# Decay attention: factored decay off the diagonal blocks, table products on the diagonal blocks only

## The chip, the cores and the metric

The kernel runs on one core of a Trainium2 chip, in one launch. The metric is the device time of that core in microseconds (us): the median of the timed runs. TensorE is called PE, its weight loads PEld, VectorE DVE, ScalarE ACT, GpSimd POOL and SyncE SP; SP does nothing here but wait and issue DMAs.

## The reference, cut to what matters

The model has two layers on 16 sequences of 512 tokens and 128 channels. One of its eight stages, "decay" (`_L0_attn_b_ref`), has 16 heads of 8 channels. Its logits are the usual product plus a bias: an incidence of two normalised "lines" of 6 numbers per token and head, times a power of the head's decay that grows with the distance of query and key.

```python
std_logits = jnp.einsum('bhqd,bhkd->bhqk', q, k) * scale
incidence = jnp.einsum('bqhp,bkhp->bhqk', read_lines, J_write)   # 6 numbers a line
weights = decays[:, None, None] ** diffs_pos[None] * past[None]  # diffs = q - k, past = diffs > 0
bias = incidence * weights[None] * bias_scale[None, :, None, None]
logits = jnp.where(causal_mask[None, None], -jnp.inf, std_logits + bias)
out = jnp.einsum('bhqk,bhkd->bqhd', jax.nn.softmax(logits, axis=-1), v)
```

## The kernel before, in words

Eight stages follow one another, with the activations in SBUF. Only the stage `decay_attention` (line 1388) is touched. It takes the 16 sequences one by one; six of them are written out in a loop body (`LOOP = 6`). Within a sequence 32 units run, `u` = 0 to 31. A unit is one head and one of two pairs of key blocks of 128: pair 0 is blocks 0 and 3, pair 1 is blocks 1 and 2. Against the queries at or behind them a pair has 512 + 128 or 384 + 256 columns, 640 in each case. Four units of a pair make a quad, and a group `g` of four heads takes eight units.

Each unit goes through these steps, and `schedule` (line 1573) writes their order out by hand for every engine:

- `I` (line 1990): PE multiplies the write lines (`kin`) with the read lines (rows 48 to 95 of the stack `qst`) into one of three PSUM slots.
- On DVE (line 2499) the slot is multiplied by the table `dtab` of the head's decay powers, 640 columns in two instructions (line 2506).
- `S` (line 2002): PE waits for that product (`biased`), adds the plain product `kst` by `qst` (line 2013) and the causal mask of the two diagonal blocks (line 2019).
- ACT takes the exponential of the 640 columns (line 2172), and frees the slot.
- `PV` (line 2022): PE multiplies with the values, twice in each quad, one unit and two units behind the quad's last.

In program order PE does `S u`, `I u+2`, then what the plan (line 1559) puts at `u`. The plan spreads the preparation of the next sequence over the units: projections at 3, 4 and 6 to 9, lines and their norms on POOL at 5 and 9, `ROOT` 13 and 15, `EXT` on POOL 16, `SIZE` on POOL 17, `PEAK` 22, `BOUND` 24. It also puts there the end of the last sequence (`TURN_Z` 16, `Y` 23) and the turning and splitting of four operands: `TURN_QK` at 12, 14 (queries, keys), 19, 21 (read lines, write lines), each followed one unit later by `MID`. Such a split turns a float32 operand of 512 columns into three bfloat16 parts: ACT casts the high part (line 2146), DVE subtracts it (line 2463), ACT casts the middle part (line 2155), DVE subtracts again (line 2472). Transposes and their results share one PSUM bank, `bench`.

The parts then go to DRAM and come back stacked, all by SP (`STACK`, line 1834). SP's queue for a sequence is: 6 writes (line 1844) of the parts of queries and keys; their stacks for groups 0 and 1, six DMAs each (lines 1790, 1796, 1801, 1803); 6 writes of the parts of the lines; their stacks for groups 0 and 1, five DMAs each; then groups 2 and 3, 11 DMAs each. That is 12 writes and 44 loads. The first `I` of a sequence waits until all 11 DMAs of group 0 have landed:

```python
if step == "I":
    if kp == 0 and j == 0:
        pe.wait_ge(stacked[g], (b + 1) * STACKED)
```

Between two sequences every engine reads a flag (`GUARD`) that says whether the logits need a shift; for the first sequence of this input they do.

## Time and profile before

| | us |
|---|---|
| median of 3 runs | 5953.36 (5951.99 to 5954.42) |
| the profiled execution | 5930.34 |
| its span, first to last instruction | 5928.5 |
| exponentials of the decay stage, first to last start | 1270.4 to 2107.5 |
| their count | 512 (16 sequences of 32) |

All times below are from the profiled execution, counted from the start of its span. Rows of the timeline name an engine, a line of the kernel, the output and the inputs, and in brackets the idle time before it with what ended it. A row with "x2" holds two instructions that follow one another. SPq is SP's queue: its duration is what the instruction that issues a DMA takes on SP, not the transfer.

### The profile page before, as it was taken

What the parts mean: (1) busy time and instruction counts of PE and PEld (TensorE: products, weight loads), DVE (VectorE), ACT (ScalarE), POOL (GpSimd) and SP (SyncE); (2) the same over time, 40 slices, a digit from 0 to 9 for tenths busy, and PEclk for the clock granted to TensorE, in tenths of its full rate; (3) what the DMA queues carried; (4) which work ended last, traced back from release to release, by engine and by line L of the source; (5) the groups of instructions that cost most, each with busy time, mean ns of one, the idle gap of its engine ahead of it and who ended that gap; (6) DMA issues with size and microseconds to landing.
All of it is one profiled execution on the core that took longest, in us unless ns stands there. A gap on an engine that the chain in (4) does not pass through costs nothing. (4 is left out here: it accounts for less than half of the span.)

```text
span 5928.5 us, 94059 instructions
## 1 busy us (share of the span) xinstructions
PE 4897.1 (83%) x29836; PEld 2487.4 (42%) x29836; DVE 3556.2 (60%) x7234; ACT 3414.8 (58%) x5486; POOL 1341.8 (23%) x1388
## 2 busy tenths in 40 slices
PE   6999678568988858848888758799999999999767
PEld 2222278524444428832222246334334334333345
DVE  5334453477777774337777761566766666666561
ACT  6999634425555543427888712565665666666413
POOL 1111035424434304532323035100000000000037
PEclk9999879779999978979999876899999999999868
DMA  3222121213323321132222222200000000000123
GB/s 81 64 64 64 40 55 39 65 57 92 90 84 96 94 50 40 39 87 50 57 57 65 55 60 46 49 1 0 0 0 0 0 0 0 0 0 0 38 60 52
DMA packets 227984, 265.41 MB, mean 45 GB/s; under 512 B 36842, under 2 KB 194378, under 8 KB 221320
## 3 DMA queue, kind: packets, MB, share of 16 engines
q1 hardware_dynamic: 184276, 194.85, 12.5%
q0 software_dynamic: 43392, 66.57, 6.3%
q8 instruction: 170, 2.79, 0.2%
q14 instruction: 146, 1.20, 0.1%
HBM read 163.86 MB, written 96.65 MB: 44 GB/s over the span
## 5 line engine op out<-in xcount | busy, mean ns | idle before, releaser
L3901 ACT ACTIVATE prob_wide<-slot_wide 128x1024 f32<-128x1024 f32 x512 | 494.0, 1016 | 149.7 <-PE slot_wide L3787 149.7
L2172 ACT ACTIVATE prob_decay<-slot_decay 128x640 f32<-128x640 f32 x512 | 359.0, 706 | 341.6 <-PE slot_decay L2019 340.6
L996 ACT ACTIVATE prob_rms<-slot_rms 128x1024 f32<-128x1024 f32 x512 | 503.6, 1088 | 54.1 <-PE slot_rms L839 51.9
L2506 DVE TENSOR_TENSOR slot_decay<-slot_decay,dtab_decay 128x512 f32<-128x512 f32 (+3 forms) x1024 | 454.2, 494 | 127.2 <-PE slot_decay L1998 100.8
L996 ACT ACTIVATE prob_relative<-slot_relative 128x1024 f32<-128x1024 f32 x512 | 498.0, 1046 | 50.2 <-PE slot_relative L839 48.6
L3787 PE MATMUL slot_wide<-qT_wide,kT_wide 64*128 64x512 f32 x2048 | 508.8, 615 | 2.7 <-ACT prob_wide L3901 2.7
L3258 POOL DMA_INDIRECT xg_choice_b<-xn_rows_choice_b,ids_choice_b x64 | 61.2, 956 | 1986.2 <-DVE ids_choice_b L3524 1967.3
L1361 DVE TENSOR_TENSOR prob_relative<-prob_relative,rtab_relative 128x1024 f32<-128x1024 f32 (+1 forms) x256 | 395.0, 1548 | 132.7 <-ACT prob_relative L996 124.6
L3800 PE MATMUL obank_wide<-prob_wide,v_wide 128*64 128x512 f32 x2048 | 467.7, 598 | 1.8 <-DVE zT_wide L3972 1.8
L3958 DVE TENSOR_TENSOR sums_wide<-sums_wide,prob_wide 128x1024 f32<-128x1024 f32 x256 | 313.6, 1225 | 31.3 <-ACT prob_wide L3901 2.8
L3874 ACT ACTIVATE rinv_wide<-rbank_wide 128x512 f32<-128x512 f32 x128 | 76.5, 597 | 409.4 <-PE rbank_wide L3811 409.4
L863 PE MATMUL obank_relative<-prob_relative,vaug_relative 128*32 128x512 f32 x2048 | 276.8, 613 | 39.5 <-DVE prob_relative L1361 37.9
L3787 PEld LDWEIGHTS slot_wide<-qT_wide,kT_wide 64*128 64x128 f32 x2048 | 176.1, 186 | 286.8 <-issue 281.7
L3748 PE MATMUL bench_wide<-wT_wide,xnT_wide 128*128 128x512 f32 x492 | 250.4, 630 | 39.1 <-ACT sq_wide L3853 19.6
L863 PE MATMUL obank_rms<-prob_rms,vaug_rms 128*32 128x512 f32 x2048 | 272.6, 604 | 2.6 <-ACT osb_rms L1005 1.9
L3800 PEld LDWEIGHTS obank_wide<-prob_wide,v_wide 128*64 128x64 f32 x2048 | 135.8, 136 | 318.0 <-issue 315.4
L3958 DVE TENSOR_TENSOR sums_wide<-prob_wide 128x1024 f32<-128x1024 f32 x128 | 156.9, 1225 | 171.1 <-ACT prob_wide L3901 171.1
L2013 PE MATMUL slot_decay<-qst_decay,kst_decay 128*128 128x512 bf16 (+3 forms) x1024 | 226.1, 303 | 35.9 <-DVE slot_decay L2506 34.2
L1998 PE MATMUL slot_decay<-qst_decay,kin_decay 128*128 128x512 bf16 (+3 forms) x1024 | 225.0, 302 | 28.6 <-ACT prob_decay L2172 13.8
L3969 DVE TENSOR_TENSOR rfix_wide<-rbank_wide,rinv_wide 128x512 f32<-128x512 f32 x128 | 88.6, 692 | 247.4 <-ACT rinv_wide L3876 247.4
L839 PE MATMUL slot_rms<-qst_rms,kst_rms 64*128 64x512 bf16 x1024 | 194.1, 387 | 33.6 <-DMA kst_rms<-scratch_rms 26.7
L839 PE MATMUL slot_relative<-qst_relative,kst_relative 64*128 64x512 bf16 x1024 | 193.4, 392 | 22.9 <-issue 17.6
(849 smaller groups left out, 10380.3 us busy)
## 6 DMA issues: line engine op xcount, KB each, us to landing
scratch_decay<-parts_decay SPq DMA_DIRECT2D x192, 128.0 KB, 2.4
qst_decay<-scratch_decay SPq DMA_DIRECT2D x128, 128.0 KB
scratch_rms<-parts_rms SPq DMA_DIRECT2D x96, 128.0 KB, 2.4
kst_rms<-scratch_rms POOLq DMA_DIRECT2D x96, 128.0 KB, 5.4
kst_decay<-scratch_decay SPq DMA_DIRECT2D x192, 64.0 KB
kin_decay<-scratch_decay SPq DMA_DIRECT2D x192, 64.0 KB
scratch_relative<-parts_relative SPq DMA_DIRECT2D x96, 128.0 KB, 2.4
kst_relative<-scratch_relative POOLq DMA_DIRECT2D x96, 128.0 KB, 6.1
```

What stands on the lines that cost most here:

```text
L839: last = nc.tensor.matmul(slot[:, u % 3, k * S:k * S + m], kst[half_rows(k), buffer[0], pair, kb * P:(kb + 1) * P], qst[half_rows(k), buff ...
L863: last = nc.tensor.matmul(obank[32 * j:32 * j + 32, c0:c1], vaug[:, vp, kb, head(g, j), :], prob[:, Q % 2, j, at + c0 - q0:at + c1 - q0], ...
L996: nc.scalar.activation(prob[:, Q % 2, p:G:2, at:at + m], slot[:, u % 3].rearrange("p (k c) -> p k c", k=2)[:, :, 0:m], ACT.Exp).then_inc(e ...
L1361: last = nc.vector.tensor_tensor(v, v, of_group(rtab, g)[:, :, :, c0:c0 + (hi - lo) * P], ALU.mult)
L2013: last = nc.tensor.matmul(slot[:, u % 3, at:at + m], kst[:, h, kb * P:(kb + 1) * P], qst[:, h, q0:S], start=not decay, stop=not decay, ski ...
L2172: nc.scalar.activation(prob[:, Q % 2, j, 0:c1 - c0], slot[:, u % 3, c0:c1], ACT.Exp).then_inc(exp_done, 1)
L2506: last = nc.vector.tensor_tensor(sl, sl, dtab[:, h, 0:m], ALU.mult)
L3748: nc.tensor.matmul(qk_bank(b, 4 * t + j), xnT[:, t * P:(t + 1) * P], wT[:, j // 2, (j % 2) * S:(j % 2 + 1) * S], start=True, stop=True).th ...
L3787: last = nc.tensor.matmul(slot[:, u % 2, hh * S:(hh + 1) * S], kT[r, Q, kb * P:(kb + 1) * P], qT[r, Q, :], start=True, stop=True)
L3800: nc.tensor.matmul(obank[W * hh:W * hh + W, :], v[:, kb, (2 * Q + hh) * W:(2 * Q + hh + 1) * W], prob[:, Q % 2, kb, hh * S:(hh + 1) * S], ...
L3901: nc.scalar.activation(prob[:, Q % 2, u % 4, :], slot[:, u % 2, :], ACT.Exp).then_inc(exp_done, 1)
L3958: add = nc.vector.tensor_tensor(sums[:, Q % 2, :], first, prob[:, Q % 2, i + 1, :], ALU.add)
```

## The change

The power of the decay between query q and key k is split where q lies in a later block than k: decay^(q-k) is a power that depends only on q's distance from the end of k's block (`qfade`) times one that depends only on k's distance to that end (`kfade`). These factors are put on the read lines (three stretches of 384, 256 and 128 columns, 768 in all, one for each key block) and on the write lines (512 columns). The two results are split into three bfloat16 parts as well, written to DRAM and stacked: the read lines into a stack of their own (`qfar`), the write lines into rows of `kst`. `kin` goes away; the unfaded write lines lie in `kst` too, and the unfaded read lines in a new stack `qin`.

- `I` has three matmuls for pair 0 and four for pair 1 (before: two); the columns are 640 as before.
- DVE multiplies only the two diagonal blocks by the table, 256 columns in one instruction, in place of 640 in two.
- Four steps are new: `FADE` 0 and 1 at units 20 and 22, `FADE_MID` at 21 and 23, each a cast on ACT and a subtraction on DVE.
- Lines are stacked with 6 numbers for a head, before with 8 (two were zero).
- `SIZE` moves from unit 17 to unit 11, as the faded read lines lie where the queries and keys lay.
- SP issues 6 more writes and 5 more loads for each group: 18 writes and 64 loads.

The rest of the diff takes out branches for other stages. Its core:

```diff
-                          root=(13, 15), lnexp=14, ext=16, size=17,
+                          root=(13, 15), lnexp=14, ext=16, size=11,
-                          peak=22, bound=24, o=(18, 25, 30), lag=2,
+                          peak=22, bound=24, fade=(20, 22), o=(18, 25, 30), lag=2,
...
+                for i, u in enumerate(at["fade"]):
+                    put(u, "FADE", i)
+                    put(u + 1, "FADE_MID", i)
...
+                def stack_far(g):
+                    heads = slice(G * g, G * g + G)
+                    r1 = FR + 4 * LC
+                    src = far_scr[0][0:2 * LC, heads, :].unsqueeze(1).to_broadcast([2 * LC, 2, G, QV])
+                    sp.dma_start(qfar[FR:r1, heads, :], src).then_inc(stacked[g], 16)
+                    for x in range(2):
+                        src = far_scr[1][:, heads, :].rearrange("(d j) h t -> d j h t", j=3)[:, 1:3]
+                        sp.dma_start(kst[FR + 2 * LC * x:FR + 2 * LC * (x + 1), heads, :], src
+                                     ).then_inc(stacked[g], 16)
+                    for st, rows_of in ((qfar, far_by_part[0]), (kst, far_by_part[1])):
+                        src = rows_of[0:3:2, :, heads, :].rearrange("a d h t -> d a h t")
+                        sp.dma_start(st[r1:r1 + 2 * LC, heads, :], src).then_inc(stacked[g], 16)
...
+                        for i in range(2):
+                            sp.wait_ge(faded_split, at["faded", i])
+                            for j in range(3):
+                                sp.dma_start(far_by_part[i][j].rearrange("d h t -> h d t"),
+                                             farts[0:LR, j, 0:QV] if i == 0 else farts[0:LR, j, QV:QV + S]
+                                             ).then_inc(far_written[i], 16)
+                        for i in range(2):
+                            sp.wait_ge(far_written[i], at["written"])
+                        for g in range(NG):
+                            if g >= 2:
+                                for l in range(NL):
+                                    for side in range(2):
+                                        if l == 0 and side == 0 and not at_start(b, -1):
+                                            sp.wait_ge(s_filled, at["used", g])
+                                        stack(g, l, side)
+                            stack_far(g)
...
                         for kb in blocks(kp):
                             q0, at, m = span(kb)
+                            if m > P:
+                                nc.tensor.matmul(
+                                    slot[:, u % 3, at + P:at + m], kst[:, h, kb * P:(kb + 1) * P],
+                                    qfar[:, h, QF[kb]:QF[kb] + m - P], start=True, stop=False, skip_group_check=True)
                             last = nc.tensor.matmul(
-                                slot[:, u % 3, at:at + m], kin[:, h, kb * P:(kb + 1) * P],
-                                qst[:, h, q0:S], start=True, stop=False, skip_group_check=True)
+                                slot[:, u % 3, at:at + P], kst[:, h, kb * P:(kb + 1) * P],
+                                qin[:, h, q0:q0 + P], start=m == P, stop=False, skip_group_check=True)
...
                     if step == "TURN_QK":
                         dve.wait_ge(hi_ready, n * PARTS + (i + 1))
+                        if i == 2:
+                            dve.wait_ge(sums_ready, n + 1)
+                            for kb in range(3):
+                                m = KV - kb * P
+                                nc.vector.tensor_tensor(far_value(0)[:, QF[kb]:QF[kb] + m],
+                                                        turned(b, i)[:, (kb + 1) * P:S], qfade[0:LR, 0:m], ALU.mult)
+                        if i == 3:
+                            nc.vector.tensor_tensor(
+                                far_value(1).rearrange("p (b k) -> p b k", k=P),
+                                turned(b, i).rearrange("p (b k) -> p b k", k=P),
+                                kfade[0:LR].unsqueeze(1).to_broadcast([LR, TPB, P]), ALU.mult)
                         nc.vector.tensor_tensor(rest[0:P if i < 2 else LR], turned(b, i), part(i, 0), ALU.subtract
                                                 ).then_inc(turn_drained, 1)
...
                     if step == "I":
-                        for kb in blocks(kp):
-                            q0, at, m = span(kb)
-                            sl = slot[:, u % 3, at:at + m]
-                            last = nc.vector.tensor_tensor(sl, sl, dtab[:, h, 0:m], ALU.mult)
-                        last.then_inc(biased, 1)
+                        own = slot[:, u % 3, at:at + 2 * step].rearrange("p (a c) -> p a c", a=2)[:, :, 0:P]
+                        nc.vector.tensor_tensor(own, own, dtab[:, h, :].unsqueeze(1).to_broadcast([P, 2, P]), ALU.mult
+                                                ).then_inc(biased, 1)
```

## Rows read from the trace of the kernel before

**Rows 1.** The page: busy time by engine, over the whole kernel

```profile
PE 4897.1 (83%) x29836; PEld 2487.4 (42%) x29836; DVE 3556.2 (60%) x7234; ACT 3414.8 (58%) x5486; POOL 1341.8 (23%) x1388
```

**Rows 2.** Window, us, busy of PE, PEld, DVE, ACT, POOL, PEclk, DMA share, GB/s

```profile
1330.00:1700.00 370.00, 328.54 (x2720) 173.10 (x2712) 282.18 (x686) 212.10 (x343) 152.31 (x196) 0.99 0.31 91
```

**Rows 3.** PE timeline of one sequence: `S` of units 18 and 19

```profile
1614.88 0.45 PE L2013 MATMUL slot_decay<-qst_decay,kst_decay 128*128 128x512 bf16 x2 [1.31 <-DVE slot_decay L2506]
...
1616.70 0.43 PE L2013 MATMUL slot_decay<-qst_decay,kst_decay 128*128 128x512 bf16 x2
```

**Rows 4.** Groups by form, 1380 to 1900: busy us, mean ns, idle before

```profile
L2506 DVE TENSOR_TENSOR slot_decay<-slot_decay,dtab_decay 128x512 f32<-128x512 f32 x156 | 108.8, 697 | 30.5 <-PE slot_decay L1998 17.1 <-issue 6.5
L2506 DVE TENSOR_TENSOR slot_decay<-slot_decay,dtab_decay 128x384 f32<-128x384 f32 x154 | 87.1, 565 | 45.0 <-PE slot_decay L1998 38.6
L2506 DVE TENSOR_TENSOR slot_decay<-slot_decay,dtab_decay 128x256 f32<-128x256 f32 x154 | 65.1, 423 | 0.0
L2506 DVE TENSOR_TENSOR slot_decay<-slot_decay,dtab_decay 128x128 f32<-128x128 f32 x156 | 45.2, 290 | 0.0
L2155 ACT CAST parts_decay<-lines_decay 128x512 bf16<-128x512 f32 x40 | 24.8, 620 | 6.8 <-DVE lines_decay L2463 5.6
```

**Rows 5.** Timeline of the same sequence: DVE at units 19 and 22, PE's BOUND

```profile
1618.92 0.69 DVE L2463 TENSOR_TENSOR lines_decay<-bench_decay,parts_decay 128x512 f32<-128x512 f32 x1 [0.46 <-ACT parts_decay L2146]
...
1623.82 0.94 DVE L2472 TENSOR_TENSOR parts_decay<-lines_decay,parts_decay 128x512 bf16<-128x512 f32 x1
...
1626.51 0.60 PE L1929 MATMUL bench_decay<-ident_decay,sizes_decay 128*1 128x128 f32 x4 [1.56 <-DVE X L2538]
```

**Rows 6.** POOL timeline of the same sequence: EXT at unit 16

```profile
1613.28 1.67 POOL L2262 TENSOR_TENSOR ext_decay<-L_decay,ss_decay 128x96 f32<-128x96 f32 x4 [8.68 <-DVE ss_decay L2403]
```

**Rows 7.** SP's queue in the same sequence: start, us on SP, line, DMAs

```profile
1621.01 0.44 SPq L1803 DMA_DIRECT2D qst_decay<-no_shift_decay  x1
...
1623.57 3.88 SPq L1844 DMA_DIRECT2D scratch_decay<-parts_decay  x6
1628.25 0.59 SPq L1790 DMA_DIRECT2D qst_decay<-scratch_decay  x1
...
1630.91 1.35 SPq L1796 DMA_DIRECT2D kin_decay<-scratch_decay  x2
1632.30 0.64 SPq L1801 DMA_DIRECT2D kin_decay<-scratch_decay  x1
```

**Rows 8.** DMA issues of one sequence: KB each, median us to landing

```profile
scratch_decay<-parts_decay SPq DMA_DIRECT2D x12, 128.0 KB, 2.6
```

**Rows 9.** An earlier sequence: last DMA of group 0, then PE's first matmul

```profile
1316.24 0.65 SPq L1801 DMA_DIRECT2D kin_decay<-scratch_decay  x1
...
1318.92 0.71 PE L1998 MATMUL slot_decay<-qst_decay,kin_decay 128*128 128x512 bf16 x4 [0.67 <-DMA kin_decay<-scratch_decay]
```

**Rows 10.** PE timeline: first matmuls of three sequences, and `S` of unit 31

```profile
1529.70 0.43 PE L1998 MATMUL slot_decay<-qst_decay,kin_decay 128*128 128x512 bf16 x2
...
1582.70 0.43 PE L1998 MATMUL slot_decay<-qst_decay,kin_decay 128*128 128x512 bf16 x2
...
1635.31 0.44 PE L2013 MATMUL slot_decay<-qst_decay,kst_decay 128*128 128x384 bf16 x2
...
1639.59 0.66 PE L1998 MATMUL slot_decay<-qst_decay,kin_decay 128*128 128x512 bf16 x3 [3.74 <-issue]
```

**Rows 11.** PE timeline: `S` of units 0 and 2, in two sequences

```profile
1584.94 0.45 PE L2013 MATMUL slot_decay<-qst_decay,kst_decay 128*128 128x512 bf16 x2 [0.84 <-DVE slot_decay L2506]
...
1588.03 0.43 PE L2013 MATMUL slot_decay<-qst_decay,kst_decay 128*128 128x512 bf16 x2
...
1643.55 0.71 PE L2013 MATMUL slot_decay<-qst_decay,kst_decay 128*128 128x512 bf16 x2 [3.24 <-DVE slot_decay L2506]
...
1648.00 0.43 PE L2013 MATMUL slot_decay<-qst_decay,kst_decay 128*128 128x512 bf16 x2
```

**Rows 12.** Windows as in rows 2, after the loop's seam

```profile
1645.00:1647.00 2.00, 2.00 (x15) 0.68 (x12) 1.57 (x4) 1.00 (x2) 0.00 (x0) 0.50 0.43 131
```

## What the change does to the time, predicted from these rows

> **What bounds the kernel now.** I read the page first. PE is the busiest engine of the whole kernel, DVE the next [rows 1]. Then I asked the windows for a calm stretch of the stage: PE is busy 89% of it, DVE 76%, ACT 57%, at a granted clock of 0.99 [rows 2]. So PE is nearest to being the limit, and DVE a close second. What decides is which of them comes last at each unit, and that is read from the timeline of one sequence, from its first `I` at 1582.70 on.
>
> Most units are PE's own work in a row, and the product is long done. Unit 18 is such a unit: `S` at 1614.88, then `I`, PV, a turn, and the next `S` 1.8 us later, with no wait [rows 3]. But `S` of unit 18 itself waited 1.31 us for the table product, as `ROOT` 1 and a `MID` stood before it on DVE. So only a few units hang on DVE, and relief of DVE is worth only what those units wait.
>
> **The table product.** By the forms, 640 columns cost 697 + 290 or 565 + 423 ns, 0.99 us a unit; 256 columns in one instruction should cost the 423 ns of that form [rows 4]. (The new one reads two strips of 128 with a repeated table; 423 ns is the nearest row, 290 + 290 the other bound.) DVE is relieved of 0.56 us a unit, 290 us over 512 units. On the path that is worth, in each sequence: 0.45 us at its start, where `S 0` waits for the first product; 0.9 us up to unit 18, from shorter products in the queue behind `ROOT` 1; 1.0 us at unit 24, where PE's `BOUND` waits 1.56 us for an addition behind two products on DVE [rows 5]. In all 2.4 us.
>
> **The new matmuls.** Columns stay 640; three or four pieces in place of two. Two pieces of 640 columns take 0.43 to 0.45 us on PE at full clock [rows 3]. No row has them in three or four pieces. Columns set the time of a stream, so I count nothing; an estimate of 0.05 us a unit (26 us in all) is the other bound, and nothing makes them cheaper.
>
> **The split of the faded lines, on DVE and ACT.** Products with `qfade` (384, 256, 128 columns): 565 + 423 + 290 ns, about 1.0 us as neighbours overlap by some 0.1 us. With `kfade` (512): 0.6 us. Subtractions: 512 columns take 0.69 us [rows 5], 768 then 0.95; two of each, 3.3 us. DVE gets 4.9 us more, all in units 19 to 23. On ACT two casts of 512 at 0.62 [rows 4] and two of 768, estimated at 0.86 from 620 ns for 512: 3.0 us, in front of exponentials. Laid out in program order from the cast of the read lines (now done at 1618.9, where DVE starts on its result; then at 1618.0, as unit 18 comes 0.9 us earlier): products 1.0, subtraction 0.6, product of unit 22 0.35, MID 2 0.6, FADE 0 0.9, unit 23 0.35, `kfade` 0.6, subtraction 0.6, FADE_MID 0 0.9, unit 24 0.35, PEAK 0.25, MID 3 0.7, and 0.8 for casts that DVE must wait for: 8.0 us. MID 3 ends at 1626.0. Before it ended at 1624.76 [rows 5]. With the 0.45 us from the start of the sequence off, the last part of the write lines is ready 42.8 us after the sequence's first `I`; before, 42.1. FADE 1 and FADE_MID 1 (0.65 each) and the cast between them come before Y and BOUND, so unit 25 comes some 2.2 us later than before, with the relief of units 18 and 24 already in it.
>
> **SIZE moved to unit 11.** On POOL it goes between the norms and EXT. POOL idles 8.68 us there, waiting for DVE's `ROOT` 1 [rows 6]; SIZE is four operations that I put at 5 us, so it is hidden.
>
> **SP's queue.** This is where I expect the time to go. Issuing a DMA holds SP for 0.59 to 0.68 us; six writes take 3.88 us. Size hardly matters: a load of 3 rows takes 0.44 us, of 16 rows 0.64 to 0.68 [rows 7]. Before, 12 writes and 44 loads at 0.65 hold SP for some 36 us; now there are 18 and 64, some 53 us. What sets the end of a sequence is the chain from MID 3 to the landing of group 0's last DMA, on which the next sequence's first `I` waits. Before: MID 3 at 1624.76, group 0's last issue at 1632.30; a write lands 2.6 us after its issue starts [rows 8], and a load 2.7, read where PE did wait for one [rows 9]. So group 0 landed at 1635.0, 10.2 us after MID 3, and PE's `S 31` stood at 1635.31 [rows 10], with `I 0` free to follow at 1635.7. The chain was hidden by 0.7 us. There is no room in it.
>
> Now, after MID 3: three writes of which the last issue starts 1.3 us later, landed 2.6 after that (3.9 us); three loads of group 0 (2.0); five loads of group 1, which stand before the new writes (3.4); six new writes (3.9), landed 1.95 us after SP is done with them; five new loads of group 0 (3.4), landed 2.05 later. Sum 20.6 us. `FADE_MID` 1 ends 2.1 us after MID 3, so it holds nothing up. PE is through with its units 12 us after MID 3 (1638 in this sequence) and would idle for more than 8.
>
> The bounds of this sum: the new DMAs are of 12 and 96 rows where the rows show 16 and 128. If an issue costs 0.44 us, as that of 3 rows does, the 22 issues shrink to 9.7 us and the chain to 16. If landings take 4 us in thicker traffic (one estimate: 35% more bytes than the 91 GB/s of rows 2), it is 24.5.
>
> A rule of the Trainium skill, "DMA: Bandwidth & Descriptors", section "Why a DMA increments its semaphore by 16 and not by 1", speaks against the change too: a transfer is spread over as many DMA engines as divide the slowest dimension of both sides. By it the line loads would go over 6 engines in place of 8, and each engine would carry the same 8 KB as before for 12 rows, 12 KB for the longer ones of `qfar`. No row here shows that; by it I would add up to 1 us to the chain, and by the rows nothing.
>
> **The clock.** At the seam of the loop PE idled from about 1635.9 to 1643.55 but for two `I` at 1639.59. From `S 0` to `S 2` then took 4.45 us (1643.55 to 1648.00), in a calm sequence 3.09 (1584.94 to 1588.03) [rows 11]; the granted clock was 0.50 beside this work, where a calm stretch has 0.99 (1.2 and 2.4 GHz) [rows 12]. That is 1.4 us. With 8 us of idle before each sequence I add 1.4 us; it could be 0 to 2. The Trainium skill, "TensorE: Matmul & The Clock Gate", section "What's actually happening", says that the throttled state is the default and activity releases it, which the rows bear out.
>
> **The sum.** From `I 0` to `I 0`: 42.8 + 20.6 + 1.4 = 64.8 us; before 53.0 (1529.70 to 1582.70) [rows 10]. That is 11.8 us for each of 15 transitions, 177 us. The seam of the loop costs 3.9 us before (1582.70 to 1639.59 is 56.9) and some 3 in the next sequence, which starts late and at the low clock; both vanish in the idle time: 170. The first sequence's setup gets 5 us longer: DVE must do the four new steps with their casts (6.6 us) and the products before the statistics of all sequences; shorter tables give 3.5 back. The last sequence gains 2. Sum +173: 5930 + 173 = 6103 for a profiled execution. The median of before is 23 us above its profiled execution, so I predict **6126 us**.
>
> **Rivals.**
> - *The chain stays hidden; the new steps cost what DVE lays out.* For it: nothing but the row of 0.44 us. It needs the chain from MID 3 below 12 us. Then a sequence costs 2.2 − 0.45 more, 26 us in all: 5980.
> - *Faster.* The chain is hidden and the new steps fall between the units, as DVE has 24% idle; then the 2.4 us of relief stand alone, 36 us: 5917. It decides at the same 12 us, and at 1.6 us of DVE time in units 19 to 24. Against it: DVE has hardly any gap there.
> - *The table product sets the rate of all units.* Then 0.45 us a unit, 230 us: 5725. Against it: PE's 89%, and a unit such as the 18th, where PE never waits.
> - *SP itself is the bound.* 82 issues at 0.8 us leave no pause; a sequence then takes 67 to 70 us: 6160 to 6205. Against it: 0.68 us is the dearest issue of these rows.
>
> **How the numbers follow.** Forecast 0.76 (with its bounds 6045 to 6190), SP as the bound 0.07, chain hidden with cost 0.06, faster 0.08, rate of all units 0.03. The range 6040 to 6200 takes in the chain from 16 to 24 us and half of the fourth rival. About 0.2% (12 us) is what a measurement can tell from no change; faster 0.10, the same 0.02, slower 0.88.
>
> **What would show it.** Right: PE's first matmul of a sequence waits 7 to 10 us for a DMA into `kst` or `qfar`; the clock drops at each sequence; the exponentials of the stage run over 1000 us in place of 837; BOUND near 46 us after `I 0`; DVE's product near 0.42 us. Wrong: no wait before that matmul; issues on SP near 0.45 us; or MID 3 much later than 43 us after `I 0`, which adds one for one.

## The result, and the profile of the changed kernel

| | before | after |
|---|---|---|
| median of the runs made side by side | 5951.77 us (8 runs) | 6149.9 us (8 runs) |
| ratio, with its 95% interval | 1 | 1.0332 (1.0316 to 1.0347) |
| span of the profiled execution | 5928.5 us | 6148.7 us |
| stage of the decay attention in it | 971 us | 1164 us |
| `I 0` to `I 0`, median of 15 | 53.0 us | 65.4 us |

The kernel is 198 us slower. In the two profiled executions the stage of the change accounts for 193 us; the other stages have the same code, and what they differ by is not the change's. A stage is counted from PE's first matmul in it to PE's first matmul of the next stage. All figures of a stage or a sequence below come from such profiled executions.

The page of the kernel after, busy time by engine and two groups (what stands behind the bar is busy us, mean ns of one, idle before it and what ended that):

```profile
PE 4967.0 (81%) x30604; PEld 2585.9 (42%) x30604; DVE 3402.4 (55%) x6857; ACT 3443.5 (56%) x5551; POOL 1341.6 (22%) x1389
...
L2375 DVE TENSOR_TENSOR slot_decay<-slot_decay,dtab_decay 128x256 f32<-128x256 f32 x512 | 219.1, 431 | 359.8 <-PE slot_decay L1932 346.8
...
L1929 PE MATMUL slot_decay<-qfar_decay,kst_decay 128*128 128x384 bf16 (+2 forms) x768 | 197.6, 293 | 171.4 <-DMA kst_decay<-scratch_far_decay 129.7 <-ACT prob_decay L2079 31.3 <-DMA qst_decay<-shifts_decay 6.4
```

The table product takes 431 ns where it took 990 [rows 4], and DVE was relieved of 154 us net [rows 1]. The last row has the loss: the first matmul of a sequence waited 130 us in all for the DMA that brings faded lines into `kst`. The window that answers to [rows 2] (us, busy of PE, PEld, DVE, ACT, POOL, PEclk, DMA share, GB/s) says the same of a calm stretch: PE is busy 79% in place of 89%, at 0.89 of its clock in place of 0.99.

```profile
1330.00:1700.00 370.00, 290.80 (x2504) 172.42 (x2505) 171.88 (x419) 186.65 (x303) 126.12 (x166) 0.89 0.34 98
```

One sequence, whose `I 0` stands at 1600.76. DVE's timeline (start, us, engine, line), from MID 3 to Y:

```profile
1643.30 0.68 DVE L2352 TENSOR_TENSOR parts_decay<-lines_decay,parts_decay 96x512 bf16<-96x512 f32 x1
1644.10 0.69 DVE L2358 TENSOR_TENSOR lines_decay<-lines_decay,farts_decay 96x512 f32<-96x512 f32 x1
...
1645.47 0.69 DVE L2363 TENSOR_TENSOR farts_decay<-lines_decay,farts_decay 96x512 bf16<-96x512 f32 x1 [0.34 <-ACT farts_decay L2068]
1646.31 0.69 DVE L2406 TENSOR_TENSOR X<-X,bench_decay 128x512 f32 x1
```

The first row is MID 3. It ends at 1643.98, 43.2 us after `I 0`; `FADE_MID` 1 ends 2.2 us later. SP's queue in the same sequence (start, us on SP, line, DMAs):

```profile
1641.30 4.51 SPq L1786 DMA_DIRECT2D scratch_decay<-parts_decay  x6
1645.86 0.81 SPq L1724 DMA_DIRECT2D qin_decay<-scratch_decay  x1
...
1648.97 0.68 SPq L1732 DMA_DIRECT2D kst_decay<-scratch_decay  x1
1649.69 0.77 SPq L1724 DMA_DIRECT2D qin_decay<-scratch_decay  x1
...
1652.69 0.68 SPq L1732 DMA_DIRECT2D kst_decay<-scratch_decay  x1
1653.41 3.77 SPq L1801 DMA_DIRECT2D scratch_far_decay<-farts_decay  x6
1659.51 0.82 SPq L1741 DMA_DIRECT2D qfar_decay<-scratch_far_decay  x1
...
1662.62 0.68 SPq L1748 DMA_DIRECT2D kst_decay<-scratch_far_decay  x1
```

Read it from MID 3 down: the last writes of parts, group 0's lines, group 1's lines (from 1649.69), six writes of faded lines, 2.3 us in which SP waits for them to land, group 0's faded lines. PE's timeline of the same stretch, with its waits in brackets:

```profile
1647.14 1.01 PE L1873 MATMUL bench_decay<-ident_decay,sizes_decay 128*1 128x128 f32 x4 [3.06 <-DVE X L2406]
1648.09 0.71 PE L1942 MATMUL slot_decay<-qst_decay,kst_decay 128*128 128x512 bf16 x2
...
1658.37 0.43 PE L1942 MATMUL slot_decay<-qst_decay,kst_decay 128*128 128x384 bf16 x2
...
1666.06 0.50 PE L1929 MATMUL slot_decay<-qfar_decay,kst_decay 128*128 128x384 bf16 x1 [7.14 <-DMA kst_decay<-scratch_far_decay]
```

`S 31` starts at 1658.37, 57.6 us after `I 0`, where [rows 10] had it 52.6 us after (1635.31, from 1582.70) with the next `I 0` free to follow; now PE stands idle for 7.14 us until the last load of group 0 has landed.

### The profile page after: what moved, and what is told of

It is laid out like the page before. It is cut to its first block and busy times, and to the rows that moved or that the text cites. A ratio compares the mean times of both kernels' runs of the same rounds, so it can differ in the third digit from the quotient of the medians.

```text
span 6148.7 us, 95797 instructions
## 1 busy us (share of the span) xinstructions
PE 4967.0 (81%) x30604; PEld 2585.9 (42%) x30604; DVE 3402.4 (55%) x6857; ACT 3443.5 (56%) x5551; POOL 1341.6 (22%) x1389
## 5 line engine op out<-in xcount | busy, mean ns | idle before, releaser
L997 ACT ACTIVATE prob_rms<-slot_rms 128x1024 f32<-128x1024 f32 x512 | 503.9, 1092 | 55.5 <-PE slot_rms L840 52.9
L2375 DVE TENSOR_TENSOR slot_decay<-slot_decay,dtab_decay 128x256 f32<-128x256 f32 x512 | 219.1, 431 | 359.8 <-PE slot_decay L1932 346.8
L1929 PE MATMUL slot_decay<-qfar_decay,kst_decay 128*128 128x384 bf16 (+2 forms) x768 | 197.6, 293 | 171.4 <-DMA kst_decay<-scratch_far_decay 129.7
L1942 PE MATMUL slot_decay<-qst_decay,kst_decay 128*128 128x512 bf16 (+3 forms) x1024 | 238.5, 317 | 7.9 <-DVE slot_decay L2375 6.7
```

The source lines that it names most:

```text
L997: nc.scalar.activation(prob[:, Q % 2, p:G:2, at:at + m], slot[:, u % 3].rearrange("p (k c) -> p k c", k=2)[:, :, 0:m], ACT.Exp).then_inc(e ...
L1942: last = nc.tensor.matmul(slot[:, u % 3, at:at + m], kst[:, h, kb * P:(kb + 1) * P], qst[:, h, q0:S], start=False, stop=False, skip_group_ ...
L2375: nc.vector.tensor_tensor(own, own, dtab[:, h, :].unsqueeze(1).to_broadcast([P, 2, P]), ALU.mult).then_inc(biased, 1)
```

## The experiments

Each kernel was run beside the kernel before. The median of the kernel before itself differed by 0.4% between sets of runs (5944 to 5969 us), so ratios are what is compared, and periods (`I 0` to `I 0`, median of 15) and stage lengths of the profiled executions for the mechanism. A period parts into two: `I 0` to the end of MID 3, and from there to the next `I 0` (the chain, when PE waits for it).

| run | ratio (95%) | stage | period | to MID 3 | from MID 3 |
|---|---|---|---|---|---|
| before | 1 | 971 | 53.0 | 42.1 | 10.9 |
| after | 1.0332 (1.0316 to 1.0347) | 1164 | 65.4 | 43.2 | 22.1 |
| 1 writes first | 1.0217 (1.0166 to 1.0267) | 1097 | 60.6 | 42.9 | 17.9 |
| 2 no far DMAs | 1.0137 (1.0089 to 1.0185) | 1032 | 56.4 | 42.8 | 13.6 |
| 3 before, with DMAs | 1.0264 (1.0203 to 1.0324) | 1136 | 63.4 | 42.6 | 22.1 |
| 4 PE kept busy | 1.0305 (1.0233 to 1.0377) | 1154 | 64.7 | 42.3 | 22.3 |
| 5 small DMAs | 1.0273 (1.0245 to 1.0301) | 1121 | 63.2 | 42.1 | 21.0 |
| 6 all loads in pairs | 1.0300 (1.0269 to 1.0331) | 1146 | 64.1 | 43.3 | 20.5 |
| 7 group 0 first | 1.0148 (1.0117 to 1.0178) | 1070 | 58.2 | 43.2 | 15.0 |
| 8 moved plan | 1.0290 (1.0258 to 1.0321) | 1149 | 64.5 | 42.2 | 21.9 |
| 9 POOL writes | 1.0238 (1.0208 to 1.0268) | 1124 | 62.7 | 41.8 | 20.7 |
| 10 before, moved plan | 1.0043 (1.0026 to 1.0060) | 995 | 54.6 | 40.6 | 13.8 |
| 11 relieved | 1.0180 (1.0157 to 1.0203) | 1092 | 60.3 | 43.6 | 16.2 |
| 12 relieved, no far DMAs | 1.0043 (1.0021 to 1.0066) | 998 | 54.1 | 43.1 | 11.1 |

### 1 to 4: where the 193 us are

**1. Writes first.** Only the order on SP differs.

```diff
-for l: write parts 2l, 2l+1; load lines l of groups 0 and 1
-write far 0, far 1; wait; load group 0 far, group 1 far, groups 2 and 3
+write parts 0, 1; load lines 0 of groups 0 and 1
+write parts 2, 3, far 0, far 1
+for g: load lines 1 (2, 3: lines 0 too), then far
```

> The changed kernel; only the order of SP's DMAs differs. The last six writes of parts, then the six far writes, come ahead of all loads; then group 0's loads of lines and far lines, then groups 1, 2 and 3 whole. The count of DMAs is the same. Theory (the chain from MID 3 to the landing of group 0 sets the period, and group 1's five line loads stand in it at 0.68 to 0.75 us each, and the far writes are issued before the first landing is waited for): group 0 lands some 7 to 8.5 us earlier, at about the time when PE's units end; period from I 0 to I 0 56 to 59 us in place of 65.3, clock drop at the start of a sequence mostly gone; about 6010 to 6050 us against 6150 of the changed kernel. Weaker form of the theory (only the five loads count, 3.6 us a sequence): 6095. Rival 1 (SP's sheer number of issues is the bound: 82 at 0.65 to 0.8 us): no change, 6150. Rival 2 (the steps on DVE and ACT carry the loss): no change either.

Period 60.6, ratio 1.0217: nearer the weaker form, 4.8 us a sequence where it had 3.6 and the large form 7 to 8.5. That the same DMAs in another order give back a third of the loss shows that order on SP matters, which neither rival allows. But the large form was my miscount: all five line loads of group 0 now stand behind MID 3, where in the changed kernel part of the wait for the writes hid two of them. SP never pauses from MID 3 to its last issue for group 0 at 1634.70 (SP's queue, then PE):

```profile
1634.70 0.68 SPq L1748 DMA_DIRECT2D kst_decay<-scratch_far_decay  x1
...
1637.81 0.50 PE L1931 MATMUL slot_decay<-qfar_decay,kst_decay 128*128 128x384 bf16 x1 [5.12 <-DMA kst_decay<-scratch_far_decay]
```

The load lands 2.4 us after SP is done with it, so most of what PE waits for is issues.

**2. No far DMAs.** The six writes, the twenty loads and the waits for them are taken out.

```diff
-for i in range(2): wait faded_split; 3 writes of farts -> far_scr
-stack_far(g)
+STACKED = 16 * 11
```

> The changed kernel without the six far writes, the twenty far loads of each sequence and the waits for them; the products, splits and matmuls on far lines stay, on whatever kst and qfar hold. It leaves out bringing the faded lines into the stacks, so its time is that of the compute steps of the change alone. Theory (the queue on SP carries nearly all of the loss): chain from MID 3 about 10.5 us as before, hidden; the period falls to 53 to 56 us, of which 1.3 us is MID 3 later after I 0, and up to 2 us the low clock of units 24 and 25; 5960 to 6000 us, that is 10 to 50 above the kernel before. Rival (the new steps on DVE, ACT and PE carry half or more of the 198 us): 6050 or more. Rival (without the queue the smaller table product makes the kernel faster): 5917.

Period 56.4, stage +61 us, ratio 1.0137. The chain is hidden again, so this is the price of the compute steps alone: 3.4 us a sequence and 9.4 of setup. It is over the 10 to 50 us expected, and a third of the loss when it stands alone; by the medians it is 82 us, two fifths (the interval of the ratio reaches from 53 to 110 us). The rival's half is not ruled out by the medians alone. PE's timeline names the largest wait, and it is not one for a DMA:

```profile
1597.28 1.01 PE L1864 MATMUL bench_decay<-ident_decay,sizes_decay 128*1 128x128 f32 x4 [3.05 <-DVE X L2395]
```

**3. The kernel before, with the DMAs of the change.**

```diff
+6 writes of 96 rows of parts -> spare   # behind group 1's lines
+wait spare_written
+for each g: 5 loads of 24 or 12 rows -> idle, counted in stacked[g]
```

The spare DMAs are all of 512 columns, where those of the faded read lines in the change have 768.

> The kernel before with the DMAs of the change added and nothing else: six spare writes of 96 rows behind group 1's loads in each sequence, a wait for them, and five spare loads of 12 and 24 rows for each group, counted in the semaphore on which PE waits for the group. Nothing of the computation is left out. Theory (the queue on SP carries the loss): chain from MID 3 to group 0 about 20 to 22 us, period 63 to 65 us in place of 53, 6100 to 6150 us. Rival (the new steps on DVE and ACT carry it): within 15 us of the kernel before, 5952. In between, the share of the 198 us that shows here is SP's share.

Period 63.4, stage +165 us. The queue alone makes 85% of the loss by the stage, 80% by the ratios (61 to 98%), with DVE, ACT and PE doing what they did before; MID 3 comes 42.6 us after `I 0`, and PE waits longer than in the changed kernel, as its units end sooner:

```profile
1584.07 0.85 PE L2025 MATMUL slot_decay<-qst_decay,kin_decay 128*128 128x128 bf16 x3 [11.95 <-DMA idle_decay<-scratch_decay]
```

The two parts do not add: 165 + 61 is more than 193. What the new steps cost PE behind MID 3 lies beside the chain in the changed kernel and costs nothing there.

**4. PE kept busy.**

```diff
+if u == 0: 9 float32 matmuls of 384 columns -> slot 0   # ahead of I 0's wait
```

> The changed kernel with nine float32 matmuls of 384 columns added on PE ahead of the first I of each sequence, into a bank that I 0 overwrites; PE would idle there waiting for a DMA. Nothing of the computation changes. Theory (the idle before each sequence drops PE's clock and costs about 1.3 us, as read at the loop's seam: 4.45 against 3.09 us from S 0 to S 2): granted clock at the start of a sequence 1.0 in place of 0.5, S 0 to S 2 about 3.1 us, period 1.3 us shorter, 20 us in all: 6130 against 6150. Rival (what is won at the start is lost again, as the period is set by MID 3 and the chain, which do not hang on PE's pace in units 0 and 1): no change. If the nine matmuls last longer than the idle (they would at 0.65 us each and 7 us of idle not, at half clock they may): up to 30 us slower.

The windows from `I 0` on (columns as in rows 2), of the changed kernel and of this one:

```profile
1601.00:1604.00 3.00, 3.00 (x17) 1.79 (x16) 1.30 (x3) 0.70 (x1) 0.00 (x0) 0.50 0.35 101
```

```profile
1663.40:1666.80 3.40, 2.42 (x27) 1.49 (x28) 1.47 (x4) 1.30 (x2) 0.00 (x0) 1.00 0.34 100
```

At `I 0` of this sequence PE had been idle for 1.30 us, the added matmuls before that. In the sequence ahead the same nine were through 3.81 us before `I 0`, and the clock had fallen again:

```profile
1599.60:1603.00 3.40, 3.01 (x19) 1.97 (x20) 1.30 (x3) 0.85 (x2) 0.00 (x0) 0.58 0.36 101
```

`S 0` to `S 2` is now 3.1 us, in the changed kernel 4.1 (medians of the 15 sequences behind the first). MID 3 comes 1.0 us sooner after `I 0`, and the stage is 10.6 us shorter. So the clock's share comes out as some 1.0 us a sequence in the profiled execution, less than the 1.4 I had read at the seam. The ratios (1.0305 against 1.0332, with intervals that overlap) can't tell 11 us apart, so that the kernel as a whole gains by it is not shown.

### 5 to 7: issues or bytes

**5. Small DMAs.** As 3, with a quarter of the bytes in the spare DMAs.

```diff
-heads G*g .. G*g+G;  spare[i, 0:96] <- 512 columns
+heads G*g .. G*g+1;  spare[i, 0:96, 0:128] <- 128 columns
```

> The kernel before with the same spare DMAs as in the run that adds them to it, at the same places and with as many rows, but with a quarter of the bytes: one head of four in the loads, 128 columns of 512 in the writes. It parts the number of issues from the bytes. If the number of issues carries the loss: period 62 to 64 us as with full bytes (63.4), ratio 1.024 to 1.028. If bytes on their way carry it: period under 60, ratio under 1.02.

Period 63.2 against 63.4 with full bytes, ratio 1.0273 against 1.0264. The number of DMAs carries the loss, by their issues and by the landing that SP waits for: 150 of run 3's 165 us stay. The bytes are worth 15 us of the stage, about 1 us of the chain (21.0 for 22.1); a spare write landed 1.7 us after its issue, with full bytes 2.3 (medians of one sequence).

**6. All loads in pairs.** Each load brings two groups: 32 loads for 64, 50 DMAs a sequence for 82, the same bytes. The writes also change places: they go in DVE's order (part 2, far 0, part 3, far 1), ahead of the loads that need them.

```diff
-heads = slice(G * g, G * g + G)
+heads = slice(2 * G * g, 2 * G * g + 2 * G)      # g in 0, 1
```

> The changed kernel with the loads of two groups of heads in one DMA, so that 32 DMAs bring what 64 brought (same bytes, 18 writes as before: 50 DMAs a sequence), and the writes of MID and FADE_MID issued in the order in which DVE finishes them, ahead of all loads that need them. Theory (number of issues on SP between MID 2 and the landing of group 0 sets the period; in the run with the writes first it was 17.9 us from MID 3 to I 0, with ten loads of group 1's read lines ahead of them): SP now idles before MID 2, 22 issues at 0.69 us follow, group 0 and 1 land 14 to 15 us after MID 3; period 57 to 58 us against 60.6 there, 65.4 in the changed kernel and 56.4 without far DMAs; about 6045 us, ratio to the kernel before 1.014 to 1.018. Rival (bytes, not issues, set the chain): landing grows with the doubled size and the period stays at 60 or more, ratio 1.021.

A clear miss: 64.1, hardly less than the changed kernel, though SP's time in issues fell from 55 to 33 us a sequence. The rival's numbers came instead. SP's last issue for the pair, PE's wait, and the window between them:

```profile
1651.31 0.69 SPq L1749 DMA_DIRECT2D kst_decay<-scratch_far_decay  x1
...
1660.78 0.50 PE L1937 MATMUL slot_decay<-qfar_decay,kst_decay 128*128 128x384 bf16 x1 [8.65 <-DMA kst_decay<-scratch_far_decay]
...
1652.00:1660.70 8.70, 0.14 (x3) 0.00 (x0) 0.34 (x2) 0.70 (x1) 0.00 (x0) 0.67 0.56 130
```

SP was done at 1652.0, and the load landed 8.7 us later, in place of 2.4 in run 1, while the DMA engines were busy 56% on average. What PE waits for is on its way and no longer SP's to issue: twice as many bytes have to land before the first unit, and the next pair's loads are issued right behind. The rival holds in this arrangement, while in the changed kernel the issues set the chain (run 5). Which DMA engine is late can't be told from the trace. The Trainium skill, "DMA: Bandwidth & Descriptors", section "Why a DMA increments its semaphore by 16 and not by 1", says that such a transfer runs on the lowest-numbered engines alone; by it all the loads of 12 rows share the same six, which would make them late while the average is 56%. No run was made to part this from the bytes as such, but the last sequence of run 7 bears on it. There the loads of groups 2 and 3 still come in pairs, SP issues nothing behind them, and its last issue ends at 2172.24. PE's first matmul of unit 16, and the window between (PE's timeline, then columns as in rows 2):

```profile
2180.93 0.50 PE L1941 MATMUL slot_decay<-qfar_decay,kst_decay 128*128 128x384 bf16 x1 [6.90 <-DMA kst_decay<-scratch_far_decay]
```

```profile
2172.20:2180.90 8.70, 1.83 (x18) 0.63 (x15) 0.59 (x2) 1.41 (x2) 0.00 (x0) 0.72 0.31 77
```

Again 8.7 us, with the engines busy 31% on average, which is 5 of 16. So loads issued behind are not needed for such a landing, and the 16 engines as a whole were not full. A few engines that carry all of it would explain both; that it is these six is not shown.

**7. Group 0 first.** Pairs only where nothing waits for them (the first lines of groups 0 and 1, and all of groups 2 and 3); the lines of decay and the faded ones come for group 0 alone. Writes in DVE's order: part 2, far 0, part 3, far 1, then the loads.

> The changed kernel with paired loads only where nothing waits for them (the read and write lines of groups 0 and 1, and all of groups 2 and 3); the lines of decay and the faded lines come for group 0 alone, then for group 1. 60 DMAs a sequence. Writes in DVE's order, ahead of the loads. Theory A (SP's issues set the chain as long as each DMA is small; in the run with pairs for all, SP was done 8.7 us before the first matmul and the bytes set it): 22 issues from MID 2 on with a landing of 2.4 us: the chain from MID 3 falls to 13.5 to 15 us, PE's units end 13.2 us after MID 3; period 57 to 58.5 us against 64.1 with all in pairs; ratio to the kernel before 1.015 to 1.019. Theory B (bytes on their way set it in both): chain 17 us or more, ratio over 1.021, no better than the run with the writes first.

Theory A, with the ratio at the edge of its range: from MID 3 15.0, period 58.2, ratio 1.0148. The 15.0 us are mostly PE's own units by now, as group 0 lands about when they end. With few issues and few bytes ahead of the first unit, PE hardly waits (0.45 us in the median):

```profile
1564.58 0.68 SPq L1748 DMA_DIRECT2D kst_decay<-scratch_far_decay  x1
...
1567.74 0.33 PE L1941 MATMUL slot_decay<-qfar_decay,kst_decay 128*128 128x384 bf16 x1 [0.17 <-DMA kst_decay<-scratch_far_decay]
```

This is the fastest form of the change found with nothing left out: it gives back 55% of the loss, by the order and the grouping of DMAs alone. Of the 99 us that remain on the stage, run 2's compute part is 61. About 9 are in the last sequence, where unit 16 waits 6.90 us for the paired loads (the row in run 6). The other 30 lie in the transitions, and 21 of them are PE's waits for group 0, over 0.9 us before 7 of the 15 sequences and 5.97 us at most.

### 8 to 12: can the compute part be had for less?

**8. Moved plan.** Run 6 with the subtractions of `FADE` and `FADE_MID` on POOL, the plan drawn forward, and parts 2 and 3 written ahead of the faded ones.

```diff
-root=(13, 15), lnexp=14, ext=16, turn=(12, 14, 19, 21), z=16, bound=24, fade=(20, 22), o=(18, 25, 30)
+root=(12, 14), lnexp=13, ext=15, turn=(12, 14, 17, 19), z=21, bound=27, fade=(18, 20), o=(22, 25, 30)
```

> The kernel of paired loads, with the four subtractions of FADE and FADE_MID moved from DVE to POOL, and the plan of units moved: ROOT 12 and 14, LNEXP 13, EXT 15, TURN 2 and 3 at 17 and 19, FADE at 18 and 20, TURN_Z at 21, TURN_O 0 at 22, BOUND at 27; SP writes parts 2, 3, then the faded ones. Nothing is left out. Theory (PE's waits in units 18 to 25, 5.5 us a sequence, and the half clock behind them come from DVE's load there): MID 3 37 to 38 us after I 0; chain from it 14.5 to 16 us, as the far lines come from POOL (1.6 us for 768 columns, estimated from its 1.05 us for 512) and SP has 22 issues after MID 2; period 51.5 to 53 us, equal to before's 53.0 or a little under, with some 9 us more of setup: ratio 0.998 to 1.004. Rival (POOL and DVE slow one another, or ACT's four added casts carry the waits): period 55 or more, ratio over 1.01.

**9. POOL writes.** As 8, with the six far writes issued by POOL.

> As the run with the moved plan, but the six writes of faded lines are issued by POOL behind its own subtractions, not by SP. Theory: SP has 16 issues after MID 2 in place of 22, 4 us less; a DMA issued by POOL lands later (5.4 us after its issue for kst in the stage ahead, 2.4 us for SP's writes), but the faded lines are ready some 2 us before SP wants them; period 49.5 to 51 us, set by PE's own work; ratio to the kernel before 0.993 to 0.998. Rival (POOL's DMAs land so late that the far loads wait): chain no shorter than with SP's writes, ratio as there.

**10. The kernel before, with the moved plan alone.**

> The kernel before with the moved plan alone (ROOT 12 and 14, LNEXP 13, EXT 15, SIZE 16, TURN 2 and 3 at 17 and 19, TURN_Z at 21, TURN_O 0 at 22, BOUND at 27) and none of the change. It tells how much of a gain in the two runs with the moved plan belongs to the plan. Theory: PE's wait of 1.56 us at BOUND and most of that of 1.31 us at S 18 go; period 50.5 to 51.5 us against 53.0; 25 to 40 us less, ratio 0.993 to 0.996. If the change's smaller table product is worth something on top, the run with POOL's writes has a period shorter than this one; if not, the change costs time in every arrangement tried here. Rival (the waits only move to other units): within 6 us of the kernel before.

All three missed: periods of 64.5, 62.7 and 54.6 us where at most 53 was expected. MID 3, expected 37 to 38 us after `I 0` in run 8, came at 42.2, 41.8 and 40.6. POOL's row of run 8 tells a part of why:

```profile
1620.43 1.29 POOL L2171 TENSOR_TENSOR ext_decay<-L_decay,ss_decay 128x96 f32<-128x96 f32 x4 [1.72 <-DVE ss_decay L2303]
```

EXT starts 28.5 us after `I 0` here (medians of 15: 29.3, in run 6 30.3), so a step named a unit earlier gained 1 us, as `ROOT` 1 stands in DVE's queue behind MID 0 whatever unit the plan names. TURN 2 was drawn forward by two units and starts at 1624.14, when EXT has ended at 1624.09. PE's waits for exponentials rose from 2.2 to 3.8 us a sequence; what of this each moved step makes was not parted. In run 10 `S 17` waits 1.83 us for DVE's queue, PE's waits for the table product rose from 2.3 to 3.7 us a sequence, and the stage of the kernel before got 24 us longer by the plan. Of run 9, DMAs issued by POOL took 0.52 us of POOL each and landed 2.5 to 3.0 us after their issue (medians), but SP then stood waiting for them until 1637.06, as the last of them was out only at 1633.2, 7.4 us after MID 3.

**11. Relieved.** Run 7 with the four subtractions on POOL, BOUND at unit 27, and parts 2 and 3 written ahead of the faded ones.

> As the run with group 0 first, but with the four subtractions of FADE and FADE_MID on POOL and BOUND moved from unit 24 to 27; the parts of lines are written ahead of the faded ones. Theory: PE's wait of 3.06 us in unit 24 and the half clock behind it go; MID 3 comes about 1.5 us sooner; but the last faded part is ready on POOL only some 3 us after MID 3, and SP's 22 issues from MID 2 on are the limit: period 55 to 56.5 us, ratio to the kernel before 1.008 to 1.013. Rival (SP is not the limit there): 53 us and 1.004. Rival (POOL's subtractions come so late that the far lines wait for them): 58 us or more, ratio 1.018.

60.3: the second rival's numbers, period over 58 and ratio 1.018. PE's wait of 3.06 us is gone and PE is through sooner (`S 31` 10.7 us after MID 3, not 14.4), but from MID 3 it is now 16.2 us for 15.0. On POOL a subtraction of 768 columns takes 1.64 us where DVE takes 0.95, so that far 0 is ready 0.6 us ahead of MID 3 in place of 1.3, and by the new order its three writes stand behind those of part 3. SP issues without a pause from MID 3 on, so it does not wait for POOL, as the rival has it; the slower subtraction and the new order were not tried apart. PE, being through sooner, idles for longer (5.0 us for 0.45, medians) and takes 3.5 us from `S 0` to `S 2` for 2.9.

**12. Relieved, no far DMAs.** Run 2 with the same two edits.

> As the run without far DMAs (the faded lines are computed and split but not brought into the stacks, which is left out), with the four subtractions on POOL and BOUND at unit 27. It tells whether the change could win if its DMAs cost nothing. Theory (what the steps cost in that run, 3.4 us a sequence, is DVE's crowd in units 22 to 25, PE's wait of 3.06 us for Y's addition ahead of BOUND, and the half clock behind it): the period falls from 56.4 to 51.5 to 53 us; with some 9 us more of setup the ratio to the kernel before is 0.994 to 1.002. Rival (the added casts on ACT and the third and fourth matmul pieces carry it): period stays over 55, ratio 1.01 or more.

Period 54.1, ratio 1.0043. The two edits give 2.3 us a sequence, so the crowd on DVE was most of the compute part, as the theory has it. But 1.1 us a sequence stay, and 5 of setup, and that lies outside the range expected (51.5 to 53 us, ratio 0.994 to 1.002). PE's own waits there are for ACT, 4.2 us a sequence where the kernel before has 1.0:

```profile
1584.57 0.34 PE L1920 MATMUL slot_decay<-qfar_decay,kst_decay 128*128 128x384 bf16 x1 [1.22 <-ACT prob_decay L2068]
```

The exponentials that free a slot stand behind the added casts; that these casts are the cause was not tried by itself. Even with its DMAs for nothing the change was no faster here than the kernel before.

## Why the prediction was right, and where it was off

Predicted 6126 us in 6040 to 6200; measured 6149.9. Sign, mechanism and size held. So did the signs named beforehand: PE's first matmul waits 7.5 us in the median for a DMA into `kst`, BOUND stands 46.4 us after `I 0`, and the exponentials of the stage run over 1022 us. Step by step:

- **What bounds the kernel, and the relief of DVE.** Right in kind. The product takes 431 ns (423 taken). Its relief was sized too large: 290 us came from a sum of durations, 0.99 us a unit, while the two products of a unit overlap and keep DVE busy for 0.89 (454.2 us for 512 units). With 219.1 us after, the relief is 235 us. PE's wait for the product in `S` fell from 34.2 to 6.7 us over the stage (groups of before, then after):

```profile
L2506 DVE TENSOR_TENSOR slot_decay<-slot_decay,dtab_decay 128x512 f32<-128x512 f32 (+3 forms) x1024 | 454.2, 494 | 127.2 <-PE slot_decay L1998 100.8
...
L2013 PE MATMUL slot_decay<-qst_decay,kst_decay 128*128 128x512 bf16 (+3 forms) x1024 | 226.1, 303 | 35.9 <-DVE slot_decay L2506 34.2
```

```profile
L1942 PE MATMUL slot_decay<-qst_decay,kst_decay 128*128 128x512 bf16 (+3 forms) x1024 | 238.5, 317 | 7.9 <-DVE slot_decay L2375 6.7
```

  The 1.0 us that BOUND was to gain did not come: its wait is 3.06 us where it was 1.56.
- **The split of the faded lines.** Subtractions of 0.95 and 0.69 us and MID 3 at 43.2 us after `I 0`, where 42.8 + 1.4 for the clock was said (44.2). Too low was the step behind it, "unit 25 comes some 2.2 us later": it comes 3.1 us later after `I 0` in the changed kernel (47.3 against 44.2) with the low clock in it, and PE's last unit starts 14.4 us after MID 3, not 12. The chain covers this; in run 2, where it doesn't, it is what the new steps cost.
- **SP's queue.** Right, and run 3 shows it by itself. The terms, in the sequence above, as measured and as predicted: last writes, landing and group 0's lines 5.7 (5.9); group 1's lines 3.7 (3.4); far writes 3.8 (3.9); their landing 2.3 (1.95); group 0's far loads 3.8 (3.4); last landing 2.8 (2.05). Sum 22.1, not 20.6. The bound of 16 us (short DMAs issue faster) was wrong: 12 rows take 0.68 us and the broadcast ones 0.77 to 0.82, more than the 0.64 of 16 rows [rows 7].
- **The landing.** It grew by 0.7 us. The count of small packets in the window of one sequence went from 580 to 780, before and after:

```profile
DMA packets 2892, 4.82 MB, mean 91 GB/s; under 512 B 580, under 2 KB 2116, under 8 KB 2884
```

```profile
DMA packets 3684, 6.51 MB, mean 100 GB/s; under 512 B 780, under 2 KB 2700, under 8 KB 3676
```

  By the rule of the Trainium skill, "DMA: Bandwidth & Descriptors", section "Why a DMA increments its semaphore by 16 and not by 1", a DMA from SP is spread over the largest number of engines up to 16 that divides the slowest dimension of both sides, and each engine raises the semaphore by a packet of its own. For a group's 16 loads that is 16 + 4 × 8 + 3 (lines and the three rows of shifts), and twice 12 + 4 × 6 (lines of decay, faded lines), 123; with 16 for each of 18 writes 4 × 123 + 288 = 780, and the trace has 780 (before 588, and 580 in a window cut at its ends). So the trace agrees with the spread over six engines that the prediction weighed; that the 0.7 us come from it was not tried.
- **The clock.** 1.4 us a sequence predicted, about 1.0 by run 4. `S 0` to `S 2` took 3.4 us or more in each sequence behind the first, in a calm one 3.09 [rows 11], and the window at 1601 has 0.50, as said.
- **The sum.** 15 transitions gave +184.7 us, 170 said. By the medians a transition costs 12.4 us more, not 11.8; the 0.6 us come from the chain and make 9 of the 15 us. The rest is the seam of the loop, which was to vanish in the idle time: the transition over it takes 68.8 us, 3.4 over the median, and PE waits 13.33 us in it:

```profile
1734.84 0.50 PE L1929 MATMUL slot_decay<-qfar_decay,kst_decay 128*128 128x384 bf16 x1 [13.33 <-DMA kst_decay<-scratch_far_decay]
```

  Setup gave +9.1 (5 said), the last sequence −0.6 (−2 said): +193 in place of +173. The 20 us are nearly all of the miss.
- **The rivals.** "SP itself is the bound" came near in its price (65.4 us, against 67 to 70) but is not the mechanism: 82 issues take 55 us of SP's 65, and run 1 gets faster with SP's work unchanged. "The chain stays hidden" is run 2: 5980 said for its cost, ratio 1.0137 or 6033 measured, as the wait ahead of BOUND and the setup had been sized too small.

## What to carry to other kernels

Before you add a DMA to a queue, lay out that queue from the last result it needs to the first instruction that waits for it, with every issue that stands between, also those for later work: here 16 more issues of 0.6 to 0.8 us, five of them for a later user, and one more landing turned a hidden chain with 0.7 us of room into a wait of 8.6 us before each sequence (130 us over 15), and undid a saving of half the work of the largest group on DVE. The number of issues and the time in which what was issued lands are two limits that lie close together: halving the first by doubling each DMA ran into the second, while small DMAs for the first user, large ones for the later ones and writes in the order in which they are ready took 7 of 12 us back. To draw a step forward in a plan gains little while an engine's queue holds its producer: MID 3, named two units earlier (some 3.3 us), came 1.1 us sooner in run 8 and 1.5 in run 10.

## What the runs showed of the hardware that I had not expected

- A pause in the middle of a sequence costs clock as well. PE idled 3.06 us in unit 24, waiting for Y's addition, and the work behind it ran at half clock (same columns as above):

```profile
1647.00:1651.00 4.00, 3.85 (x20) 1.41 (x21) 1.57 (x5) 0.70 (x1) 0.00 (x0) 0.50 0.24 74
```

  `S 25`, right behind, took 0.71 us in place of 0.43 to 0.45. The Trainium skill, "TensorE: Matmul & The Clock Gate", section "What's actually happening", has the throttled state as the default that activity releases, and the rows agree. In run 4 it was 1.00 behind 1.30 us of idle and 0.58 behind 3.81 us (the windows shown there), so not every pause costs it.
- Time on SP per issue hardly goes by bytes, and does not fall from 16 rows (0.64 [rows 7]) to 12: 0.68 us for 12 rows of 4 KB, 0.69 to 0.70 for 12 rows of 8 KB, 0.77 for 24 rows of 6 or 12 KB, 0.60 for writes of 96 or 128 rows. A quarter of the bytes in run 5 left the medians of the spare loads at 0.69 to 0.77.
- The same far writes issued by POOL take 0.52 us of POOL each and land 2.5 to 3.0 us after the issue, where SP's of 144 KB land after 2.4 (medians of one sequence).
